# Softmax of self-attention: the row maximum subtracted by VectorE, or given to ScalarE's exponential as its bias

## The diff under test

The subtraction on VectorE and its buffer are gone. VectorE's row maximum is stored negated. ScalarE evaluates the exponential head by head, 16 instructions over 100 columns each, reading the scores in PSUM and taking the head's column of negated maxima as its bias. The waits on the end of the subtraction become waits on the maximum (ScalarE) and on the exponentials (TensorE), and VectorE waits for the exponentials of the sequence before ahead of overwriting the maxima.

```diff
--- before.py
+++ after.py
@@ -105,7 +105,6 @@
         vl = sb("vl", [S, H, VW], fp16)
         smax = sb("smax", [S, 4, 4])
         big = sb("big", [S, 2 * H * S])
-        sm = big[:, 0:H * S].rearrange("p (i h s) -> p i h s", i=4, h=4)
         pr = big[:, H * S:].rearrange("p (h s) -> p h s", h=H)
         rb2 = big[:, 0:QKW]
         caus = big[:, H * S:H * S + 4 * S]
@@ -229,7 +228,7 @@
         hi_ready, lo_ready = sem("hi_ready"), sem("lo_ready")
         qkT_made, qkT_kept = sem("qkT_made"), sem("qkT_kept")
         v_step, v_ready = sem("v_step"), sem("v_ready")
-        s_made, smax_made, sm_made, p_ready = sem("s_made"), sem("smax_made"), sem("sm_made"), sem("p_ready")
+        s_made, smax_made, p_ready = sem("s_made"), sem("smax_made"), sem("p_ready")
         pT_made, ph_kept, pT_kept, av_made = (sem(n) for n in ("pT_made", "ph_kept", "pT_kept", "av_made"))
         rec_made, o_ready = sem("rec_made"), sem("o_ready")
         oT_made, oT_kept = sem("oT_made"), sem("oT_kept")
@@ -486,10 +485,12 @@
                     nc.scalar.copy(zT[:].rearrange("p c s -> p (c s)"), bank[6][:, 0:KC * S]).then_inc(zT_kept, 1)
                 b = on(3)
                 if b is not None:
-                    act.wait_ge(sm_made, b + 1)
+                    act.wait_ge(smax_made, b + 1)
                     at_least(act, pT_made, 4 * b)
-                    nc.scalar.activation(pr.rearrange("p h s -> p (h s)"),
-                                         sm.rearrange("p i h s -> p (i h s)"), ACT.Exp).then_inc(p_ready, 1)
+                    for n in range(H):
+                        last = nc.scalar.activation(pr[:, n], scores[0:S, n // 4, n % 4 * S:(n % 4 + 1) * S], ACT.Exp,
+                                                    bias=smax[:, n // 4, n % 4:n % 4 + 1])
+                    last.then_inc(p_ready, 1)
                 b = on(2)
                 if b is not None:
                     act.wait_ge(qkT_made, b + 1)
@@ -661,8 +662,9 @@
                 b = on(2)
                 if b is not None:
                     dve.wait_ge(s_made, b + 1)
+                    at_least(dve, p_ready, b)
                     sv = scores[0:S, :, 0:4 * S].rearrange("p i (h s) -> p i h s", h=4)
-                    nc.vector.tensor_reduce(smax[:], sv, AX.X, ALU.max).then_inc(smax_made, 1)
+                    nc.vector.tensor_reduce(smax[:], sv, AX.X, ALU.max, negate=True).then_inc(smax_made, 1)
                 b = on(0)
                 if b is not None:
                     if not second(b):
@@ -689,13 +691,6 @@
                     nc.vector.tensor_tensor(o[:].rearrange("p (i n d) -> p i n d", i=4, n=4), ov[:, :, :, 0:DK],
                                             rec[:].unsqueeze(3).to_broadcast([S, 4, 4, DK]),
                                             ALU.mult).then_inc(o_ready, 1)
-                b = on(2)
-                if b is not None:
-                    sv = scores[0:S, :, 0:4 * S].rearrange("p i (h s) -> p i h s", h=4)
-                    dve.wait_ge(smax_made, b + 1)
-                    at_least(dve, p_ready, b)
-                    nc.vector.tensor_tensor(sm, sv, smax[:].unsqueeze(3).to_broadcast([S, 4, 4, S]),
-                                            ALU.subtract).then_inc(sm_made, 1)
             def set_up():
 
                 dve.wait_ge(m_made, 1)
@@ -961,7 +956,7 @@
                     last.then_inc(qk_made, 1)
                 b = on(2)
                 if b is not None:
-                    at_least(pe, sm_made, b)
+                    at_least(pe, p_ready, b)
                     if first(b):
                         pe.wait_ge(m_kept, 1)
 
@@ -1033,7 +1028,7 @@
                 b = on(1)
                 if b is not None:
                     if first(b):
-                        pe.wait_ge(sm_made, B)
+                        pe.wait_ge(p_ready, B)
                         pe.wait_ge(ld["ctx"], 64)
                     pe.wait_ge(z2_ready, b + 1)
                     at_least(pe, z2T_kept, b)
```

## What the kernel has to compute

```python
def _layernorm(x, eps=1e-05):
    ...
def _L0_attn_ref(x, Wq, bq, Wk, bk, Wv, bv, Wo, bo, token_positions):
    ...
    Q, K, V = (split_heads(Q), split_heads(K), split_heads(V))   # 16 heads of 16
    Q = _rope(Q, pos)
    K = _rope(K, pos)
    scale = 1.0 / jnp.sqrt(jnp.float32(D_K))
    scores = jnp.einsum('bhqd,bhkd->bhqk', Q, K) * scale
    scores = jnp.where(causal, scores, NEG_INF)
    weights = jax.nn.softmax(scores, axis=-1)
    attn = jnp.einsum('bhqk,bhkd->bhqd', weights, V)
    ...
x = x + _L0_attn_ref(_layernorm(x, axis=-1), ...)
x = x + _L0_xattn_ref(_layernorm(x, axis=-1), ctx_1024, L0_xattn_W, L0_xattn_b)
x = x + _L0_ffn_ref(_layernorm(x, axis=-1), L0_ffn_Wg, L0_ffn_W1, L0_ffn_W2)
```

## Where the time went without the edit

| | before |
|---|---|
| median of three runs | 308.37 us (308.28 to 308.5) |
| the profiled execution | 308.03 us, its span 306.1 us |
| TensorE matmul busy (PE) | 208.1 us, 68% |
| VectorE busy (DVE) | 164.0 us, 54% |
| ScalarE busy (ACT) | 114.3 us, 38% |
| GpSimd busy (POOL) | 116.8 us, 38% |
| exponential, L491 | 8 of 1.54 us |
| mean granted TensorE clock | 0.817 |

### Its profile

One profiled execution on the slowest core, in us unless ns is written; L12 is line 12 of the kernel. 1 busy time (PEld: TensorE's weight loads), 2 busy tenths in 40 slices (PEclk: granted clock), 3 DMA queues, 4 the chain that ended last, 5 costly groups with the idle time before them and its releaser, 6 DMA issues.

```text
span 306.1 us, 5531 instructions
## 1 busy us (share of the span) xinstructions
PE 208.1 (68%) x1784; PEld 151.1 (49%) x1784; DVE 164.0 (54%) x389; ACT 114.3 (37%) x225; POOL 116.8 (38%) x152
## 2 busy tenths in 40 slices
PE   0195907697977979774899999732022289999971
PEld 0162504566655565563576867521011168778851
DVE  5013275869577685935535756537967413343420
ACT  2001244386675747756223444320000034444430
POOL 2233182566685856636111221110001577222222
PEclk9999565778879797976559999985555579999998
DMA  6899804003304031230000111110000368300000
GB/s 178 221 334 379 224 19 139 1 18 123 132 8 137 0 137 36 103 139 0 2 1 13 41 40 42 40 41 0 0 0 0 86 203 162 91 31 25 0 2 0
DMA packets 11390, 24.11 MB, mean 79 GB/s; under 512 B 1830, under 2 KB 7513, under 8 KB 11242
## 3 DMA queue, kind: packets, MB, share of 16 engines
q1 hardware_dynamic: 9577, 19.34, 19.9%
q0 software_dynamic: 1792, 4.49, 5.6%
HBM read 21.37 MB, written 3.47 MB: 81 GB/s over the span
## 4 chain that ended last, share of the span: by engine, by line
PE 46%; DVE 22%; issue 13%; POOL 7%; ACT 4%; DMA 4%; SPq 1%; DVEq 0%; POOLq 0%; ACTq 0%
PE scores L1157 9%; PE bank L960 7%; PE scores L1166 7%; DVE smax L665 4%; PE bank L950 3%; DMA big<-causal_dram 3%; PE bank L925 3%; DVE big L784 2%; DVE top L782 2%; DVE pl L657 2%; PE bank L934 2%; DVE z L619 2%; PE bank L913 2%; POOL rstd L315 2%; PE scores L973 2%
## 5 line engine op out<-in xcount | busy, mean ns | idle before, releaser
L1157 PE MATMUL scores<-ctxT,w1h 128*128 128x128 f16 x224 | 27.5, 229 | 2.2 <-issue 1.4
L312 POOL TENSOR_TENSOR veps<-mv,eps 100x1 f32<-100x1 f32 x24 | 4.5, 190 | 56.1 <-DVE mv L613 56.1
L1157 PE MATMUL scores<-ctxT,w1l 128*128 128x128 f16 x112 | 24.6, 225 | 0.0
L960 PE MATMUL bank<-wqkv,zT 128*100 128x512 f32 x32 | 23.9, 887 | 0.5 <-ACT zT L486 0.5
L657 DVE TENSOR_TENSOR pl<-bank,ph 100x400 f16<-100x400 f32 x32 | 17.5, 568 | 10.8 <-ACT ph L510 10.5
L468 POOL DMA_INDIRECT out_dram<-ctxN,row_out x12 | 12.2, 1019 | 25.9 <-DVE ctxN L891 25.6
L925 PE MATMUL bank<-vh,ph 100*128 100x17 f16 x128 | 13.2, 175 | 12.8 <-DVE pl L657 12.5
L1166 PE MATMUL scores<-w2h,ctxT 128*128 x112 | 20.7, 272 | 1.5 <-DVE ctxT L895 1.3
L412 POOL TENSOR_TENSOR qk<-t,rb 100x512 f32<-100x512 f32 x8 | 10.2, 1280 | 29.8 <-DVE t L651 29.8
L584 ACT CAST ctxT<-scores 128x256 f16<-128x256 f32 x14 | 5.2, 372 | 43.1 <-PE scores L1145 43.1
L913 PE MATMUL bank<-idf,big 100*100 100x100 f32 x128 | 18.8, 281 | 3.3 <-ACT big L491 2.7
(11 more groups left out here) (207 smaller groups left out, 582.5 us busy)
## 6 DMA issues: line engine op xcount, KB each, us to landing
w_in<-w_dram SPq DMA_DIRECT2D x16, 512.0 KB, 4.3
ctxT<-ctx_t_dram SPq DMA_DIRECT2D x1, 2888.0 KB, 16.3
ctxN<-ctx_n_dram SPq DMA_DIRECT2D x2, 1024.0 KB, 20.4
ctxN<-ctx_n_dram SPq DMA_DIRECT2D x1, 840.0 KB, 16.2
table<-xs SPq DMA_DIRECT2D x8, 100.0 KB
table<-qk SPq DMA_DIRECT2D x8, 100.0 KB
wqkv<-wqkv_t_dram SPq DMA_DIRECT2D x1, 768.0 KB, 4.9
xs<-x_dram SPq DMA_DIRECT2D x1, 600.0 KB
```

The costliest lines, as they stand in the source:

```text
L960: last = mm(bank[6][0:S, 0:QKW], zT[:, c], wqkv[:, c, 0:QKW], start=(c == 0), stop=(c == KC - 1))
L1157: last = mm(bank[1][:, f * SLOT:(f + 1) * SLOT], wp[:, expert[b], n, w], xp[1 - k][:, n], start=(n == 0 and wp is w1h and xp is xh), stop= ...
```

## A guess before measuring

The prediction took a ring of waits through TensorE, VectorE and ScalarE to bound the self-attention steps. Seven steps at 1.5 us gave 10.5 us, less about 1 us, for 318 us, range 312.5 to 322.5.

## Timing with the edit

Run time went up by 3.1%.

The changed kernel takes 317.69 us (median of 4 runs, 316.43 to 327.14) against 308.32 us (305.66 to 308.5) for the kernel before in the same comparison. The ratio is 1.0311, with a 95% interval of 1.0226 to 1.0396: it is slower by about 3%. The profiled execution took 318.65 us, its span is 316.7 us.

A forecast was written before the change was run, and what follows sets the result against it.

The forecast's parts named there:

- a ring of waits: Self-attention steps: no engine full; waits run through TensorE, VectorE and ScalarE, from q and k projection to row maximum; step about 13.4 us.
- Dropping the subtraction: End of VectorE's step: removing its 1.81 us lets the exponential start at most 0.26 us earlier, as ScalarE first copies zT.
- Sixteen instructions at 0.24 us: ScalarE ahead of sTq and sTk: one 1.54 us exponential becomes sixteen at 0.24 us each, from 340 ns less 0.10 overlap.
- 1.5 us in each of seven steps: Score matmuls, needing sTq and sTk, start 1.5 us later in seven steps, and the ring behind them moves too: 10.5 us.
- About 1 us less because the last of them has no projection: Last of the seven steps: about 1 us taken off, as no projection runs there and the earlier start counts.
- The new wait of the mask matmuls for the exponentials: TensorE ahead of the score matmuls: the wait ends at 93.74, before sTk is ready, and adds nothing.
- The way to the other side: Exponentials at about half the price hide behind the projection, freed VectorE time tells in last steps: about 306.5 us; faster 6%.

## Afterwards

### Why the prediction came out right

The change makes the kernel slower by 9.4 us (317.69 us against 308.32 us, ratio 1.0311, interval 1.0226 to 1.0396). The main cause: one exponential of 1.54 us over 1600 columns became sixteen of 100 columns with a bias column, 3.87 us together, and they stand on ScalarE ahead of the two copies (sTq, sTk) without which TensorE can't start the next scores. The block is 2.33 us longer. Of that, 1.45 us is the bias column, 0.09 us for each instruction: with an immediate in its place the same sixteen took 2.42 us and the kernel 309.9 us (307.43 to 312.93, the kernel before 307.77 beside it). The other 0.9 us is the price of fifteen more instructions, 0.06 us apiece: a single exponential from PSUM took 1.51 us and the kernel 307.87 us, against 307.3. What the number of instructions adds is mostly hidden behind TensorE's work, so the 1.45 us of the bias column, which come on top, carry most of the kernel's loss.

Point by point:

- *The kernel is bound by a ring of waits and not by a full engine, so a longer ScalarE block ahead of the scores counts in full once it outlasts TensorE's own work.* Borne out. The change adds 18.6 us of ScalarE work; with 13.9 us added to the kernel before at a place where ScalarE waits for the heads' matmuls, the ratio was 1.0001 (0.9957 to 1.0045).
- *Dropping the subtraction is worth next to nothing, since it stands at the end of VectorE's step.* Borne out: with the subtraction gone and one exponential kept, the ratio was 1.0027 (0.9979 to 1.0075). With a longer block the subtraction may count: both kernels that cut the exponential and kept it were slow, 314.44 us with a block of 2.92 and 330.05 with 4.41, but no run takes it out of them alone.
- *Sixteen instructions at 0.24 us, read from a biased activation of 340 ns less an overlap of 0.10 us; 3.94 us together with the last one's overlap.* Measured 3.87 us, 0.242 us each. Both parts were low and made up for each other: a mean exponential lasts 395 ns, and its neighbour starts 0.16 us before it ends ((3.87 - 0.395) / 15 = 0.23 us from start to start). The row of 340 ns was itself a small activation from PSUM with a bias column, whose pairs take 0.58 us and so start 0.24 us apart, which is why the difference fitted. The cut without a bias column cost 2.92 us from SBUF and 2.42 us from PSUM. The Trainium skill, ScalarE: Activation LUTs, under What ACT_TABLE_LOAD costs, says that each pointer operand adds about 93 ns to an activation and that neighbours overlap by about as much. On the operand the runs agree, with (4.41 - 2.92) / 16 = 93 ns from SBUF and (3.87 - 2.42) / 16 = 91 ns from PSUM. On the overlap they agree from SBUF (94 ns, with and without the bias column), and from PSUM it was 163 ns with it and 177 without.
- *1.5 us in each of seven steps.* Right as an average, and not step by step. In the changed kernel the score matmuls start 5.58 us after the zT copy in each of the six steps with a projection. In the kernel before they started after 5.99, 3.60, 3.74, 4.03, 4.01 and 4.04 us, when TensorE was ready; the forecast took its figure from the fourth. The six steps grew by 0.16, 2.04, 2.30, 1.56, 1.72 and 1.49 us, 9.3 together where 6 x 1.5 = 9.0 was forecast (8.8 and 7.5 against two other kernels with a single exponential, whose time is that of the kernel before).
- *About 1 us less because the last of them has no projection.* This step failed, in its sign. The prediction counted the last of the seven steps as 0.5 us; it grew most, by 2.65 us (12.75 to 15.40; two other kernels with a single exponential have 12.97 and 13.41 there), and 1.4 us more came behind it. Without a projection TensorE has nothing to hide the block behind: already in the kernel before the score matmuls of that step waited 2.16 us for sTk, so hardly any of the 2.33 us of longer block was hidden. The exponentials don't start sooner either, because ScalarE is busy with the casts of the experts' weights right up to them, in both kernels. ScalarE in the kernel before and in the changed one:

```profile
128.18 1.04 ACT L534 CAST w2h<-w_in 128x1024 f16<-128x1024 f32 x1
129.34 1.54 ACT L491 ACTIVATE big<-big 100x1600 f32<-100x1600 f32 x1
```

```profile
135.43 1.04 ACT L535 CAST w2h<-w_in 128x1024 f16<-128x1024 f32 x1
136.38 3.85 ACT L491 ACTIVATE big<-scores,smax 100x100 f32<-100x100 f32 x16
```

- *The new wait of the mask matmuls for the exponentials adds nothing.* Borne out. They do wait, 0.70 us in one step of the changed kernel and 4.41 us in the last, but the score matmuls behind them wait another 0.59 us for sTk, and in the last step sTk ends at 141.67 us, 0.06 us ahead of their start. The kernel with a single exponential from PSUM has this wait too and lost nothing.
- *The way to the other side, a block that pipelines at half the price and hides.* The prediction put that kernel at 306.5 us. It is near what happens without the bias column: at 2.42 us most of the added block is hidden, and the kernel took 309.9 us (307.43 to 312.93) where the kernel before took 307.77. It wasn't shown to be faster.

The total of 318 us came out near the measured 317.69 although the end of the self-attention was missed by 3.6 us: 0.5 us for the last step against 2.65, and nothing against the 1.4 us behind it. In the trace this was offset by a first exponential that started 2.23 us sooner, of which 0.87 us is the subtraction that it no longer waits for and 1.36 us came from a zT copy that was ready earlier, at 47.13 us; in the other kernels it was ready anywhere between 44.40 and 49.00 us, whatever was changed. In the profiled executions the span grew by 10.6 us, where the sum of the prediction is 9.5. The nearness of the total is partly luck, and so is that of the 0.24 us per instruction, whose two parts were both low; the cause is not.

### What to carry to other kernels

Moving a subtraction into an activation's bias saves one pass of VectorE, but it forces a cut at every group that has its own bias, and each piece pays for being an instruction (0.06 us here) and for its bias column (0.09 us here). With sixteen groups of 100 columns that more than doubled the time of the exponentials (1.54 to 3.87 us), to free 1.81 us of VectorE at a place where, with the single exponential, nothing much waited for it. Before such a move, ask not how busy the engine is that gets the work, but what stands behind it in its queue and how long the others can wait for that: here 0.8 us in a mean step with a projection (six steps grew by 9.3 us where their blocks grew by 14.0), but from 0.03 to 2.2 us from one step to the next, and nothing in the step without. One step is too few to read it from.

### What the runs showed that was not expected

Exponentials are cheaper from PSUM than from SBUF by about 0.03 us for each instruction, whatever its length: sixteen of 100 columns took 2.42 us from PSUM and 2.92 us from SBUF without a bias column, 3.87 and 4.41 us with one, and one over 1600 columns 1.51 and 1.54 us. A small one from PSUM lasts longer in the trace (395 ns against 364 with a bias column, 317 against 271 without), but the next one starts so much sooner that the row is shorter. So the duration of one instruction doesn't tell what a row of them takes. A second point is how uneven the ring is: the steps of the kernel before range from 12.54 to 14.46 us, and its medians lay between 307.3 and 308.4 us from one comparison to the next, with single runs from 304.58 to 310.84 us. And the ring leaves less room when TensorE is faster: in the kernels with one exponential from PSUM and with ten unused ones added elsewhere, the score matmuls of two middle steps wait for sTk, 0.21 us in the first kernel and 0.5 us in the second. The granted clock was 0.89 to 0.99 in the 15 us up to those steps, and 0.84 in the kernel before, where no middle step waits.
